# A two-layer attention and mixture-of-experts block: expert-layer routing on VectorE split by tile, six gather buffers, squares and result copies on ScalarE

## The edit

`result` moves from VectorE to ScalarE, at the end of ScalarE's iteration. Where phases 2 and 3 are prepared, six of the eight blocks of squares become ScalarE activations that also sum, two a tile at tiles 5, 6 and 7; VectorE keeps the last pair. VectorE's long slices are cut: statistics, normalisation and scaling go over two tiles each, and the routing steps stand one to a tile. `X_AT` goes from 9 to 10 and `SLOTS_AT` from 16 to 20. The weights of the chosen experts (`combine_weights`, `slot_weights`) come after the slot rows. The slots matmuls share one accumulation of 46 columns (16 matmuls for 32). Gather buffers go from 4 to 6, and GpSimd scales its row block one iteration earlier and ahead of `give_y`.

```diff
-LN_AT, GATHER_AT, RMS_AT, X_AT = 4, 4, 8, 9
+LN_AT, GATHER_AT, RMS_AT, X_AT = 4, 4, 8, 10
...
-    XB, SL = 4, 3
-    SLOTS_AT = X_AT + 7
+    XB, SL = 6, 3
+    SLOTS_AT = X_AT + 10
...
+                ph, i = divmod(n, NTILE)
+                if i == RMS_AT + 3 and ph + 1 < PH:
+                    scale_rest(ph + 1)
                 if n >= LAG:
                     give_y(n - LAG)
-                ph, i = divmod(n, NTILE)
-                if i == RMS_AT + 4 and ph + 1 < PH:
-                    scale_rest(ph + 1)
...
+            def squares(n, t):
+
+                act.wait_ge(gathered, 2 * (HT * (n - B) + t + 2))
+                act.wait_ge(misc_full, index[("slots", n - 1)] + 1)
+                rows = xnT[:].rearrange("p c q -> p (c q)").rearrange("p (t d) -> p t d", d=D)
+                for j in (t, t + 1):
+                    nc.scalar.activation(rows[:, j, :], z[:, (n % B) * HT + j, :], ACT.Square,
+                                         accum_out=mv[:, j, 1:2]).then_inc(squared, 1)
+
+            def result(n):
+                act.wait_ge(y_full, n + 1)
+                if n >= SL:
+                    act.wait_ge(y_out[n % SL], 16 * (n // SL))
+                nc.scalar.copy(yo[:, n % SL, :], yb[:]).then_inc(y_ready, 1)
...
-                if n < B and i == LN_AT + 1:
+                if n < B and i == LN_AT + 2:
                     act.wait_ge(ln_var, n + 1)
...
+                    ph, i = divmod(n, NTILE)
+                    side(ph, i)
+                    if B <= ph + 1 < PH and 0 <= i - GATHER_AT - 1 < 3:
+                        squares(ph + 1, 2 * (i - GATHER_AT - 1))
+                if n >= 2:
+                    result(n - 2)
...
-                    for t in range(DVE_SCALES if n else HT):
+                if n < PH and 0 <= i - RMS_AT < 2:
+                    for t in (range(0, 3), range(3, DVE_SCALES if n else HT))[i - RMS_AT]:
...
+                if n < PH and i == X_AT + 3:
+                    choose_groups(n)
                 if n < PH and i == X_AT + 4:
-                    choose_groups(n)
+                    rank_groups()
                 if n < PH and i == X_AT + 5:
                     choose_experts(n)
                 if n < PH and i == X_AT + 6:
                     count(n)
-                if n < PH and i == X_AT + 6:
+                if n < PH and i == X_AT + 7:
                     sort(n)
+                if n < PH and i == X_AT + 8:
+                    place_rows()
+                if n < PH and i == X_AT + 9:
+                    place_tiles()
                 if n < PH and i == SLOTS_AT:
-                    weights_and_table(n)
+                    expert_table(n)
                     rows_of_slots(n)
+                if n < PH and i == SLOTS_AT + 1:
+                    combine_weights()
+                if n < PH and i == SLOTS_AT + 2:
+                    slot_weights(n)
```

More of the change, by code:

```diff
@@ L1681, in take @@
                     pe.wait_ge(flags_ready, n + 1)
[L1682 to L1685, removed]
+                    for j in range(NS):
+                        last = nc.tensor.matmul(bank[:, 0:2 * NTILE], in_row[:, j, :], in_tile_tq[:, j, :],
+                                                start=(j == 0), stop=(j == NS - 1))
                 else:
@@ L1838, in _ @@
             high_x(0)
-            for n in range(ALL + 1):
+            for n in range(ALL + 2):
                 if n < ALL:
@@ L2056, in side @@
                     dve.wait_ge(dve_steps, s.n)
-                    for t in range(HT):
+                if n < B and 0 <= i - LN_AT < 2:
+                    first = HT // 2 * (i - LN_AT)
+                    for t in range(first, first + HT // 2):
                         s.mark(eng.bn_stats(st6[:, t, :], xn[:, t, :]))
                     dve.wait_ge(dve_steps, s.n)
-                    for t in range(HT):
+                    for t in range(first, first + HT // 2):
                         s.mark(eng.bn_aggr(mv[:, t, :], st6[:, t, :]))
+                if n < B and i == LN_AT + 1:
                     dve.wait_ge(dve_steps, s.n)
@@ L2069, in side @@
                     s.mark(eng.tensor_tensor(mv[:, :, 1], mv[:, :, 1], sd[:, 0, :], ALU.mult))
-                    for t in range(HT):
+                if n < B and 0 <= i - LN_AT - 2 < 2:
+                    first = HT // 2 * (i - LN_AT - 2)
+                    for t in range(first, first + HT // 2):
                         zt = z[:, b * HT + t, :]
@@ L2084, in side @@
                         add_results(n - B, t)
-                if B <= n < PH and 0 <= i - GATHER_AT < 4:
-                    dve.wait_ge(gathered, 2 * HT * (n - B) + 4 * (i - GATHER_AT + 1))
-                    if i == GATHER_AT:
-                        dve.wait_ge(misc_full, index[("slots", n - 1)] + 1)
-                    squares(n, 2 * (i - GATHER_AT))
+                if B <= n < PH and i == GATHER_AT + 3:
+                    dve.wait_ge(gathered, 2 * HT * (n - B + 1))
+                    dve.wait_ge(misc_full, index[("slots", n - 1)] + 1)
+                    squares(n, HT - 2)
                 if n < PH and i == RMS_AT - 1:
                     dve.wait_ge(dve_steps, s.n)
+                    if n >= B:
+                        dve.wait_ge(squared, 3 * HT // 4 * (n - B + 1))
                     root(1, rms_var, (1.0 if n < B else 1.0 / D, RMS_EPS))
@@ L2142, in _ @@
             low_x(0)
-            for n in range(ALL + 2):
+            for n in range(ALL + 1):
                 first_next = (n + 1) % NTILE == 0
```

34 lines of the change are left out of this document (18 added, 16 removed).

## The program it belongs to

```
z = layernorm(x)                                   # x after attention
for _ in range(2):
    xn = z * rsqrt(mean(z*z) + 1e-6) * norm_w      # [T, 256]
    macro = softmax(xn @ w_macro.T)                # 4 groups, the best 2 are taken
    micro = softmax(xn @ w_micro)                  # 2 experts in a group, the best 1 is taken
    h = silu(xn @ w1[e].T)                         # for each of the token's two experts, 512 wide
    z = z + sum over the two of weight * (h @ w2[e].T)
out = x + z
```

## Where the time went without the edit

| | us |
|---|---|
| median of 3 runs | 1156.84 (1156.81 to 1160.27) |
| the profiled execution | 1155.64 |
| its span, first to last instruction | 1153.9 |
| granted TensorE clock, mean | 0.857 of full |
| TensorE busy with matmuls | 932.0 (81%) |
| VectorE busy | 676.3 (59%) |
| ScalarE busy | 383.6 (33%) |
| GpSimd busy | 408.0 (35%) |

### One profiled run, no edit

The page is one execution under the profiler, slowest core; times in us unless marked ns, Lnnn a source line. Parts: engine busy times, 40 slices in busy tenths (PEclk is TensorE's granted clock), DMA queues, the critical chain, the costliest instruction groups (busy, mean ns, idle before and its releaser), DMA issues. The chain is left out here.

```text
span 1153.9 us, 17505 instructions
## 1 busy us (share of the span) xinstructions
PE 932.0 (81%) x5672; PEld 681.4 (59%) x5672; DVE 676.3 (59%) x1506; ACT 383.6 (33%) x623; POOL 408.0 (35%) x421
## 2 busy tenths in 40 slices
PE   4768098989999999999996047897979797979992
PEld 2554075556555656565564036786868686868892
DVE  6841775656594848484601954737483648465644
ACT  0424101243434333434453233432333233423330
POOL 5110724260246051501002604433553354436541
PEclk8879555699999988899997557988998898989996
DMA  7151270245466354626105621221232133213523
GB/s 255 52 131 37 101 184 10 98 136 123 105 175 160 79 138 138 171 68 155 42 25 214 238 73 42 87 79 42 87 116 82 47 110 117 95 42 111 183 69 128
DMA packets 84797, 125.39 MB, mean 109 GB/s; under 512 B 26467, under 2 KB 56934, under 8 KB 84582
## 3 DMA queue, kind: packets, MB, share of 16 engines
q1 hardware_dynamic: 75494, 99.96, 29.7%
q0 software_dynamic: 8832, 24.13, 6.3%
q10 hardware_dynamic: 384, 0.13, 0.0%
HBM read 82.62 MB, written 41.44 MB: 108 GB/s over the span
## 5 line engine op out<-in xcount | busy, mean ns | idle before, releaser
L1099 DVE TENSOR_REDUCE mx<-ring 128x1 f32<-128x512 f32 (+2 forms) x356 | 186.0, 552 | 114.8 <-PE ring L966 82.7
L898 ACT ACTIVATE Pt<-spair 128x1024 f32<-128x1024 f32 (+1 forms) x192 | 154.8, 811 | 259.8 <-PE spair L1005 198.8
L962 PE MATMUL ring<-K,Q 96*128 96x512 f32 (+2 forms) x356 | 148.7, 443 | 40.1 <-DMA Q<-q_parts_scratch 34.6
L1612 POOL DMA_INDIRECT y_tokens<-yo,y_row x92 | 97.9, 1064 | 207.6 <-DVE yo L2134 198.1
L1000 PE MATMUL spair<-Q,K 97*128 97x512 f32 (+3 forms) x384 | 164.9, 429 | 6.7 <-issue 3.9
L1819 ACT ACTIVATE h<-hb 128x512 f32<-128x512 f32 x92 | 55.0, 598 | 261.1 <-PE hb L1721 261.1
L1001 PE MATMUL spair<-Q,K 96*128 96x512 f32 (+3 forms) x384 | 140.9, 367 | 0.0
L962 PEld LDWEIGHTS ring<-K,Q 96*128 96x128 f32 x356 | 75.4, 219 | 79.1 <-DMA Q<-q_parts_scratch 32.8
L1604 POOL DMA_INDIRECT xd<-x_tokens,x_row x92 | 100.3, 1090 | 54.5 <-issue 26.7
L2127 DVE TENSOR_TENSOR xTlo<-xb,xThi 128x256 fp32r<-128x256 f32 x92 | 38.9, 423 | 122.8 <-ACT xThi L1831 121.2
L1000 PEld LDWEIGHTS spair<-Q,K 97*128 97x128 f32 x384 | 82.2, 214 | 30.9 <-ACT Pt L898 14.7
(11 more groups left out here) (324 smaller groups left out, 1741.0 us busy)
## 6 DMA issues: line engine op xcount, KB each, us to landing
K<-k_parts_scratch SPq DMA_DIRECT2D x64, 192.0 KB, 5.4
Q<-q_parts_scratch SPq DMA_DIRECT2D x64, 192.0 KB, 5.9
Q<-q_parts_scratch SPq DMA_DIRECT2D x128, 96.0 KB, 2.9
yg<-y_tokens SPq DMA_DIRECT2D x32, 256.0 KB, 3.2
q_parts_scratch<-qhi SPq DMA_DIRECT2D x8, 768.0 KB, 3.8
q_parts_scratch<-qlo SPq DMA_DIRECT2D x8, 768.0 KB, 4.3
w1lo<-in_w1T SPq DMA_DIRECT2D x8, 512.0 KB, 9.5
w2lo<-in_w2T SPq DMA_DIRECT2D x8, 512.0 KB, 9.9
```

What stands on the lines that cost most here:

```text
L898: nc.scalar.activation(Pt[:, n % 2, 2 * pair:2 * pair + 2, off:QB], spair[pair][:, :, off:QB], ACT.Exp).then_inc(p_ready, 1)
L962: last = nc.tensor.matmul(bank[:, 0:hi - lo], Q1[0:MROW, slot, qt * P:(qt + 1) * P], K[0:MROW, slot, lo:hi], start=True, stop=not masked)
L1099: nc.vector.tensor_reduce(mx[:, h, col:col + 1], bank[:, 0:width], X, ALU.max).then_inc(ring_free, 1)
L1612: pool.indirect_dma_start(ys_d[ph % B], at, yo[:, n % SL, :], None, bounds_check=2 * T + NTILE * P - 1).then_inc(y_out[n % SL], 16)
```

## Timing with the edit

The edit saved 4.5% of the run time.

The changed kernel takes 1099.13 us (median of 4 runs, 1086.88 to 1111.25) against 1156.82 before; the ratio is 0.955 (95% interval 0.948 to 0.963). Its profiled execution took 1101.52 us with a span of 1099.7. Time and range were forecast as 1102 and 1093 to 1115.

What follows compares the result with a forecast made beforehand. TensorE bounds outside VectorE's long slices, VectorE inside them. 1155.64 + 3.0 (prologue) - 18.9 (phase 0) - 2 x 19.1 (phases 1, 2) = 1101.5, stated as 1102; own range 1097 to 1108, with rivals A to D 1093 to 1115.

Steps and rivals of the forecast that it cites:

- Gather and squares: Tiles 4 to 8 of phases 1 and 2: tiles 5 to 7 gain 3.1 us, tile 8 0.5, together 3.6.
- Scaling, transposes, logits: Tiles 9 to 13, with the exponential: 26.6 us in place of 31.15, a gain of 4.6 a phase.
- rival B: The clock pays more: logits too stay at the high level, up to 2 us a phase go, 1096; chance 0.13.
- Routing: Tiles 14 to 21: pieces below or near the 2.56 us allowance, 29.2 us in place of 40.06, gain 10.9.
- the forecast's own signs of being wrong: TensorE waiting for `yo`, a phase's first `hb` waiting over 1.2 us, or routing-stretch tiles lasting over 3.7.
- Phase 0: Same routing and transposes (15.5 us gained), plus 3.4 from cutting the layer norm's slices: gain 18.9.
- ScalarE: Copy and squares, 0.4 us each, are hidden; after a table switch Silu is 0.2 late, within the 0.3 slack.
- rival C: Silu's table load is late, 1.3 us beyond the slack after each of seven returns: 9 us, 1111; chance 0.03.
- GpSimd: Its scaling and phase-end waits, with fetches and scatters queued behind, taken as nothing; 0 to 4 us a boundary.
- rival A: New waits give gain back: 4 us at three boundaries, 2 more in the prologue, 1116; chance 0.14.
- Prologue: Before tile 0: copies for the logits 2.1 us later, 0.9 of VectorE idle uncovered; loss 3.0 (1 to 6).
- The tail: Phase 3, which prepares nothing, and the tail were to stay as they were, no gain or loss.

Runs made afterwards that it cites:

- the small write: Changed kernel with only one eighth of the scaled rows written for phases 2 and 3; 1115.30 us, ratio 0.967 to the kernel before.
- the later scaling: Changed kernel with GpSimd's scaling one iteration later, 12 in place of 11; median 1107.65 us of two runs (1123.85, 1091.45).
- the second profile of the same kernel: The changed kernel run again without edits; median 1100.95 us of 6 runs, ratio 0.961 to the kernel before.
- the kernel with joined steps: Changed kernel with counting, sorting and both one-hot matrices in one slice at tile 16; 1125.10 us, ratio 0.980 to the kernel before.

## Looking back

### Why the prediction came out as it did

The time was forecast at 1102 and measured at 1099.1, the gain of the profiled execution at 54 and measured at 54.1. That closeness is partly luck: the three phases gave 49.2 us and not 57.1, and 5.3 + 2.3 us came from places where the forecast had zero. (The sum of 1101.5 and the 1.2 between median and profiled execution make 1102.7, not 1102; it changes nothing.)

- **Gather and squares.** Right to a few hundredths: tiles 5 to 7 10.46 (10.5), tile 8 5.08 (5.1). The undone squares cost 2.2 a phase and the undone copy 0.4, all at tile 8. They do not add up to 3.6, and by the earlier trace rows they should not: the copy's 0.33 counts in each of tiles 5 to 7, 1.0 in all, only as long as the squares hold the cycle above the tile.
- **Scaling, transposes, logits.** Tiles 9 to 13 were to take 26.6; they take 27.4 in phase 1, 28.5 in phase 2 and 28.0 in phase 0. The term that was mis-sized is the transposes' tile. Idle time of 0.65 before them, ended by VectorE, did not occur: the last four scales take 0.42 each, not the 0.53 of the earlier trace rows (1.66 us for four, begun at 840.23, after GpSimd's own scaling had ended at 839.98). In its place stand 0.7 to 0.9 us without a releaser, which the small write showed to hang on the write of the rows on the DMA engines, and in phases 0 and 2 waits of 0.43 and 1.19 for fetched rows, which did not occur with the later scaling. In the kernel before TensorE waited for VectorE in this stretch, and neither could be seen. The 13.4 for tiles 12 and 13 was met (13.5) with some luck: other profiles have 11.8 at a granted clock of 1.00 and 14.7 at 0.77 there, the first of which is rival B's mechanism.
- **Routing.** Tiles 14 to 21 take 30.3 for the 29.2 forecast, before 40.1. The splitting does what the sum said (5.0 us and more come back when three steps are joined). Mis-sized are TensorE's inserts: counts and slots cost 1.0 each and not 0.66 and 0.55, as tiles 16 and 20 of 4.5 show; some 0.4 us comes on top of the matmuls. With that one of the forecast's own signs of being wrong came in, tiles of the routing stretch over 3.7, though its sum had already put these two at 4.0 to 4.2.
- **Phase 0.** 15.9 for 18.9: the norm's part came out at 3.1 (3.4), the other misses are those above, at their larger size.
- **ScalarE.** Hidden, as said: Silu waits for TensorE even behind a table load. The page of the Trainium skill (ScalarE: Activation LUTs, section What ACT_TABLE_LOAD costs) is met in its 1.28 us for the load; its drain on top shows in no row here, and rival C fell with it. TensorE waits for `yo` 0.9 us in all, another of the signs, but only in the last tile of the kernel, and in the kernel before it was 1.0 there.
- **GpSimd.** Taken at zero with 0 to 4 us a boundary: the phase boundary is clean (the first `hb` of phases 1 to 3 waits 1.11, and tile 22 could even lose its special order), but the other block, 6.36 us at the scaling, goes with 1.6 us of waits for rows. That is the mechanism of rival A at a tenth of its price.
- **Prologue.** 2.6 us longer for 3.0: the logits wait 1.94 longer (2.1), VectorE sits idle 0.81 before counting (0.9). By the second profile of the same kernel, with a prologue of 83.1, the loss would be over 4.
- **The tail.** That phase 3 and the tail stay is the step that failed outright. From phase 3 to the end it is 104.3 us for 106.6, and 104.6 to 105.6 in the ten other profiles with the copy on ScalarE. The order of the last copy and the last addition changed with the copy's engine, and the scatter that ran beside the addition shrank from 2.27 to 0.98; the last tile and all behind it take 27.3 to 28.1 us with the copy on ScalarE, 29.1 in the two kernels with the copy on VectorE.
- **What comes before 620 us.** The first transpose stands at 616.22 against 621.48 with the same instructions. It moves from 610 to 642 in the profiles of this study, latest where the granted clock was lowest (0.73 against 0.83 between 100 and 350 us, above). So 5.3 us of the profiled gain are taken as chance and not as the change. The median of the runs moved by 57.7 us, and chance of this kind is in it too.

### What to carry to other kernels

Where one engine feeds another once per tile, find the length of side work that fits in a tile (here 3.5 less 0.93 of its own duties) and cut every slice below it; work beyond it costs its length less the lead that has built up (6.4 less 1.4 us with three steps joined), and more where the clock falls behind the stall; work below it costs nothing, and moving work to another engine gains only near that edge or beyond it. After such a cut look at what had been covered: DMA bursts and a blocked queue that lay under the old stalls are the next to show. And when a constant of a schedule moves, look at every table kept beside it: `X_AT` went up by one, `HI_AT` stayed as it was, and that put three weight pieces between the copies that the logits wait for, which held the logits 1.9 us longer.

### What the runs showed that I had not expected

- A write of 1 MB that fills the DMA engines (busy share 1.09 for 2.2 us) goes with a wait of TensorE of 0.7 to 0.9 us without a releaser in the profile; with an eighth of the write it is gone.
- A scatter issued by GpSimd takes 0.98 us alone and 2.27 while VectorE runs a 128x2048 addition beside it; the kernel's last scatter is on the path to the end.
- The two tiles with the logits and the exponential, the same instructions each time, take 11.8, 13.5 or 14.7 us and more at granted clocks of 1.00, 0.87 and 0.77: 3 us that come and go, in the kernel with joined steps between the phases of one execution (11.8, 15.0, 11.9).
